# Masks written into PSUM by ScalarE ahead of the row scores, in a fused two-layer transformer kernel

**Trace summary.** One profiled execution on the slowest core, in us unless ns is written; L12 is line 12 of the kernel. 1 busy time (PEld: TensorE's weight loads), 2 busy tenths in 40 slices (PEclk: granted clock), 3 DMA queues, 4 the chain that ended last, 5 costly groups with the idle time before them and its releaser, 6 DMA issues.

```text
span 445.5 us, 14079 instructions
## 1 busy us (share of the span) xinstructions
PE 386.2 (87%) x5404; PEld 292.5 (66%) x5404; DVE 301.6 (68%) x1032; ACT 195.0 (44%) x399; POOL 115.3 (26%) x185
## 2 busy tenths in 40 slices
PE   2489969699999999999999899989998999794587
PEld 1446757576687658766877587758775777483466
DVE  8742552777877687768777777787768776757451
ACT  1305410364357434843484357435743554353124
POOL 3432010423222313231422151314122401140204
PEclk9857995999999999999999999999999999996579
DMA  4553273005100510051005200430033000000000
GB/s 149 72 130 126 44 111 142 4 16 63 33 15 10 67 37 15 0 67 39 13 0 57 49 1 13 49 57 0 13 42 42 0 15 3 2 8 5 0 1 13
DMA packets 24739, 16.96 MB, mean 38 GB/s; under 512 B 2688, under 2 KB 23424, under 8 KB 24704
## 3 DMA queue, kind: packets, MB, share of 16 engines
q1 hardware_dynamic: 21424, 14.00, 17.1%
q10 hardware_dynamic: 3280, 2.49, 3.4%
HBM read 9.02 MB, written 1.05 MB: 23 GB/s over the span
## 4 chain that ended last, share of the span: by engine, by line
PE 46%; issue 21%; DVE 16%; POOL 6%; DMA 4%; SPq 3%; ACT 2%; DVEq 1%; POOLq 0%; ACTq 0%
PE A L813 5%; PE A L810 4%; DMA K<-parts_s 4%; PE M L917 4%; PE O L832 3%; PE M L832 3%; PE F L992 3%; POOL l_rs_s L419 3%; DVE l_xn_s L1233 2%; PE M L960 2%; PE M L961 2%; PE A L790 2%; POOL inter L448 2%; PE F L873 2%; SPq L288 2%
## 5 line engine op out<-in xcount | busy, mean ns | idle before, releaser
L448 POOL TENSOR_TENSOR inter<-inter,cbs 128x256 f32<-128x256 f32 x64 | 44.4, 725 | 86.3 <-ACT cbs L616 85.5
L416 POOL TENSOR_TENSOR l_ve_s<-l_mv_s,eps 128x2 f32<-128x2 f32 x32 | 6.2, 195 | 159.6 <-DVE l_mv_s L1228 159.6
L1258 DVE TENSOR_REDUCE mx<-A 128x4 f32<-128x384 f32 x64 | 35.4, 554 | 15.8 <-PE A L790 15.4
L992 PE MATMUL F<-md_s,inter 128*128 128x128 f32 x288 | 42.7, 283 | 0.9 <-POOL inter L448 0.9
L543 ACT ACTIVATE PT<-A 128x512 f32<-128x512 f32 x64 | 36.9, 593 | 13.5 <-PE A L813 12.9
L992 PEld LDWEIGHTS F<-md_s,inter 128*128 128x128 f32 x288 | 37.6, 191 | 5.5 <-POOL inter L448 3.4
L917 PE MATMUL M<-PG,AT 128*128 128x128 f32 x256 | 36.3, 283 | 0.0
L1233 DVE TENSOR_SCALAR l_xn_s<-x_s,l_mv_s,l_rs_s 128x128 f32<-128x128 f32 x64 | 23.6, 411 | 16.8 <-POOL l_rs_s L419 16.7
L609 ACT ACTIVATE ga<-M 128x256 f32<-128x256 f32 x48 | 18.4, 382 | 34.9 <-PE M L961 34.9
L785 PE MATMUL A<-mask_s,identb 128*128 128x384 bf16 x64 | 23.2, 362 | 12.0 <-DMA K<-parts_s 8.7
L908 PE MATMUL F<-BV,G 128*128 128x512 f32 x64 | 33.0, 597 | 0.0
(11 more groups left out here) (243 smaller groups left out, 851.5 us busy)
## 6 DMA issues: line engine op xcount, KB each, us to landing
Q<-parts_s SPq DMA_DIRECT2D x40, 64.0 KB
K<-parts_s SPq DMA_DIRECT2D x34, 64.0 KB
x_s<-in_x SPq DMA_DIRECT2D x8, 128.0 KB, 2.4
ctxT_s<-in_ctxT SPq DMA_DIRECT2D x8, 128.0 KB, 2.5
ctxn<-in_ctx SPq DMA_DIRECT2D x8, 128.0 KB, 2.3
ctx_all<-in_ctxT SPq DMA_DIRECT2D x1, 1024.0 KB, 6.6
out<-y SPq DMA_DIRECT2D x8, 128.0 KB, 1.9
K<-parts_s ACTq DMA_DIRECT2D x14, 64.0 KB
```

The costliest lines, as they stand in the source:

```text
L448: pool.tensor_tensor(inter[:, c, :], inter[:, c, :], cbs[:, c % 4, :], ALU.mult)\
L992: last = pe.matmul(Y[:, P * t:P * t + P], inter[:, c, P * t:P * t + P], md[:, c, :], start=(c == 0 and t == 0), stop=(c == MC - 1), skip_g ...
L1258: v.tensor_reduce(mx[:, HG * hg:HG * hg + HG, t], A[(k + 1) % 2][:, 0:HG * KT] .rearrange("p (h c) -> p h c", c=KT), AX.X, ALU.max).then_i ...
```

**Old kernel.**

- time, median of 3: 445.44 us (443.4 to 445.69)
- the profiled execution: 447.23 us, span 445.5 us
- mean granted TensorE clock: 0.939 of full speed
- TensorE matmuls busy: 386.2 us, 87%
- VectorE busy: 301.6 us, 68%
- ScalarE busy: 195.0 us, 44%
- GpSimd busy: 115.3 us, 26%
- row mask products (64): 23.2 us busy, 362 ns each in the page's modelled durations
- row score products (1024): 24.3 us busy

**Reference program.**

```python
scores = jnp.einsum('bhnrd,bhncd->bhnrc', qb, kc)
...
band = (c >= r) & (c <= r + Bk)
valid = band[None] & ((b_idx > 0) | (c[None] >= Bk))
scores = jnp.where(valid[None, None], scores.astype(jnp.float32), neg_inf)
attn = jax.nn.softmax(scores, axis=-1).astype(q.dtype)
```

```python
g = jnp.einsum('nh,ehm->enm', x, w_gate)
u = jnp.einsum('nh,ehm->enm', x, w_up)
inter = jax.nn.silu(g) * u
y_e = jnp.einsum('enm,emh->enh', inter, w_down)
y = jnp.einsum('ne,enh->nh', combine, y_e)
```

**Change tried.** From batch 2 on, the mask of a row unit is copied by ScalarE from SBUF into the PSUM bank (`put_mask`), and the 16 score products accumulate on it. In place of the mask product a one-column product of zeros stands on TensorE, and the waits for the free bank move to ScalarE. Each copy gets a place in ScalarE's program. `values_proj` opens its PSUM bank only with its first product. On TensorE the gate and up products of chunk 4 go ahead of row unit 2. Units of batches 0 and 1 keep the mask product.

```diff
@@ -58,7 +58,7 @@
 
 COUNT = {"x_in": 16, "ctxT_in": 16, "ctx_in": 16, "qk_rows": 16 * 2 * len(COMBOS), "max_rows": 32, "out_st": 16,
          "xres": 1, "xnT_ps": 1, "xnT_sb": 1, "qk_ps": 1, "qk_sb": 4, "split_r": 1, "split_mid": 1, "parts": 1,
-         "v_ps": 1, "v_sb": 1, "s_ps": 8, "rowmax": 8, "maxT_ps": 1, "max_hi": 1, "max_lo": 1,
+         "v_ps": 1, "v_sb": 1, "s_ps": 8, "mask_in": 8, "rowmax": 8, "maxT_ps": 1, "max_hi": 1, "max_lo": 1,
          "st_ps": 8, "probs": 8, "pv_ps": NB, "rden": 2, "o_div": 2, "op_ps": 1, "x1": 1, "x1_kept": 1,
          "q1_max": 1, "q1_clip": 1, "q1_rec": 1, "q1_s": 1, "q1_inv": 1, "q1_big": 2, "q1_int": 1, "q1T_ps": 1, "q1b_ps": 1,
          "q1T_sb": 1, "q1b_sb": 1, "h_ps": 2, "h_sb": 2, "c_mid": HC, "c_left": HC, "c_all": HC, "th": 2, "silu": 2,
@@ -130,6 +130,7 @@
         ident, identb, ones = sb("ident", [P, P]), sb("identb", [P, P], BF16), sb("ones", [P, P])
         mask_s = sb("mask_s", [P, T, KT], BF16)
         mask_t = sb("mask_t", [P, 2, WIN], BF16)
+        none = sb("none", [P, 1], BF16)
         denom = sb("denom", [P, HG, HG * D0])
         pick = sb("pick", [96, EC, 2, M1], BF16)
         mhalf, eps = sb("mhalf", [P, T]), sb("eps", [P, T])
@@ -235,7 +236,7 @@
         N_SUMS = 16 * 2
         N_MOE = 16 * (len(MOE_LOADS) + 1)
 
-        FILLS = ["mhalf", "eps", "pad", "ident", "identb", "mask_s", "mask_t", "K", "K_empty", "denom", "ones",
+        FILLS = ["mhalf", "eps", "none", "pad", "ident", "identb", "mask_s", "mask_t", "K", "K_empty", "denom", "ones",
                  "cparts"] + ["denom_own"] * HG + ["V", "pick"]
         CONSTS = ["ident", "identb"] + ["mask_s"] * 10 + ["mask_t"] * 3 + ["pick"] * PARTS
 
@@ -616,18 +617,40 @@
                 nc.scalar.activation(cbs[:, 2 * (k % 2):2 * (k % 2) + 2, :].rearrange("p c s -> p (c s)"), CB[k % 2], ACT.Copy)\
                     .then_inc(sem["cb_sb"], 1)
 
-            def moe(b):
-                for c in range(2, AHEAD):
-                    experts(b, c)
+            def put_mask(b, k):
+
+                if k == 0:
+                    have(act, "probs", b - 1)
+                elif k == 1:
+                    have(act, "v_sb", b)
+                else:
+                    have(act, "rowmax", b, k - 2)
+                nc.scalar.activation(A[(k + 1) % 2][:, 0:HG * KT].rearrange("p (h c) -> p h c", c=KT),
+                                     mask_s[:, k // 4:k // 4 + 1, :].broadcast_to([P, HG, KT]), ACT.Copy)\
+                    .then_inc(sem["mask_in"], 1)
+
+            def moe(b, rows):
+                def mask(k):
+                    if rows is not None:
+                        put_mask(rows, k)
+
+                experts(b, 2)
+                experts(b, 3)
+                mask(2)
+                experts(b, 4)
+                mask(3)
                 have(act, "cT_ps", b)
                 have(act, "cb_ps", b - 1)
                 nc.scalar.activation(cT[:, :], MB[2][0:96, 0:P].bitcast(BF16), ACT.Copy).then_inc(sem["cT_sb"], 1)
                 weights(b, 0)
                 weights(b, 1)
+                mask(4)
                 for c in range(AHEAD, MC):
                     experts(b, c)
                     if c in (AHEAD, AHEAD + 2):
                         weights(b, (c - AHEAD) // 2 + 2)
+                    if c < MC - 1:
+                        mask(c)
                 nc.scalar.preload_act_table_set("exp_and_others")
 
             nc.scalar.preload_act_table_set("exp_and_others")
@@ -699,12 +722,15 @@
                     tokens4(t - 1)
                 if stage1:
                     gram_values(t, 3)
+                if nxt:
+                    put_mask(t + 1, 0)
+                    put_mask(t + 1, 1)
                 if stage2:
                     logits(t - 1)
                     experts(t - 1, 0)
                     experts(t - 1, 1)
                 if stage2:
-                    moe(t - 1)
+                    moe(t - 1, t + 1 if nxt else None)
 
             front(0)
             proj(0)
@@ -759,7 +785,7 @@
                 have(pe, "probs", b - 1)
                 for n in range(NB):
                     last = pe.matmul(A[0][:, P * n:P * n + P], ctxT[:, WIN * n:WIN * n + KEYS], wv,
-                                     start=True, stop=True)
+                                     start=(n == 0), stop=True, skip_group_check=True)
                 last.then_inc(sem["v_ps"], 1)
 
             def qk_proj(b):
@@ -775,15 +801,20 @@
                 for k in range(first, last):
                     t, hg = k // 4, k % 4
                     bank = A[(k + 1) % 2]
-                    if k == 0:
-                        have(pe, "qk_sb", b)
-                        have(pe, "probs", b - 1)
-                    elif k == 1:
-                        have(pe, "v_sb", b)
+                    if not isinstance(b, int) or b >= 2:
+
+                        have(pe, "mask_in", b - 2, k)
+                        pe.matmul(bank[:, 0:1], identb[:, :], none[:, :], start=False, stop=False, skip_group_check=True)
                     else:
-                        have(pe, "rowmax", b, k - 2)
-                    pe.matmul(bank[:, 0:HG * KT], identb[:, :], mask_s[:, t:t + 1, :].broadcast_to([P, HG, KT]),
-                              start=True, stop=False, skip_group_check=True)
+                        if k == 0:
+                            have(pe, "qk_sb", b)
+                            have(pe, "probs", b - 1)
+                        elif k == 1:
+                            have(pe, "v_sb", b)
+                        else:
+                            have(pe, "rowmax", b, k - 2)
+                        pe.matmul(bank[:, 0:HG * KT], identb[:, :], mask_s[:, t:t + 1, :].broadcast_to([P, HG, KT]),
+                                  start=True, stop=False, skip_group_check=True)
                     for h in range(HG):
                         for j in range(P // QT):
                             q0 = P * t + QT * j
@@ -1005,8 +1036,8 @@
                 gate_up(b, 2)
                 scores(1)
                 gate_up(b, 3)
+                gate_up(b, 4)
                 scores(2)
-                gate_up(b, 4)
                 scores(3)
                 turn_weights(b)
                 gate_up(b, 5)
@@ -1485,6 +1516,7 @@
 
                 put("mhalf", mhalf[:, :], -0.5)
                 put("eps", eps[:, :], LN_EPS)
+                put("none", none[:, :], 0.0)
                 put("pad", ctxT[:, 0:WIN], 0.0)
                 put("ident", ident[:, :], 0.0)
                 put("identb", identb[:, :], 0.0)
```

**Outcome.** Run time went up by 6.1%.

The changed kernel takes 473.14 us (median of 10 runs, 468.68 to 478.08), the kernel before 445.56 us (440.97 to 450.02). The ratio is 1.061, with a 95% interval of 1.055 to 1.067: 27.6 us slower between the medians. The profiled execution has a span of 472.3 us against 445.5.

A forecast was written before the change was run, and what follows sets the result against it. TensorE was taken to bind the stage; late masks (+0.5, +1.5, +1.1 us) less 1.3 us of saved products gave about +2.0 us per iteration, +12 us over six, hence 457 us, 80% range 449 to 463.

The forecast's parts named there:

- waits of 1.5 us at unit 4 and 1.0 to 1.1 us at unit 5: TensorE's row units 4 and 5: masks land late behind ScalarE's weight copies, stalling 1.5 and 1.0 to 1.1 us per iteration.
- The smaller terms: Per iteration in the experts: about +0.5 us for late masks 0, 1 and 3, at most 1.3 us back from shorter products.
- 0.5 us for routing weights that come late to TensorE: Copies 0 and 1 precede the logits' tanh on ScalarE; about 0.5 of their 0.8 us arrive; mask 3 about as late.
- The 0.16 us that a shorter product gives back: TensorE's mask product takes about 0.16 us in the chain; eight give back at most 1.3 us per iteration.
- The terms as written: Sum per iteration: +0.5, +1.5, +1.1, less 1.3 and with small overlaps, about +2.0 us.
- six iterations: +12 us: Whole kernel: the per-iteration loss of about 2.0 us, taken over six iterations, adds 12 us.
- TensorE's idle time before unit 0 wouldn't absorb the delay: Before unit 0: the delay passes on, as 8.18 us of row spreading hang on key scores; 1.46 us idle absorbs none.
- The strongest way to the other side: Masks 4 and 5 copied early enough, 1.0 to 1.3 us per iteration kept: 438.5 us; faster by over 0.5% given 0.09.

**Why the prediction missed.**

The direction was forecast, the size was not: 457 us (449 to 463) against 473.1. The forecast took mask products off TensorE, put ScalarE copies of the mask in their place, and added up, per iteration, the time that TensorE would wait for copies less the time that it would save; this sum times six was the answer. The main cause of the loss is where the mask copies stand in ScalarE's program. The copies for row units 4 and 5 are behind copies of routing weights that finish only when TensorE is already at the unit. With these two copies moved ahead, and nothing else, the kernel took 453.6 us instead of 473.1.

- Where the copies would be late, and by how much, was read rightly for units 4 and 5. Forecast were waits of 1.5 us at unit 4 and 1.0 to 1.1 us at unit 5, masks 6 and 7 in time; an iteration of the changed kernel with full clock has 1.43 and 1.16 us, and none at 6 and 7. The waits alone, put into the kernel before without any copy, cost 14.7 us.
- The smaller terms came out partly by luck. The forecast had 0.5 us for routing weights that come late to TensorE, as copies 0 and 1 delay the tanh ahead of them, and for copy 3. In an iteration of the changed kernel with full clock throughout, TensorE doesn't wait for the routing weights; its 0.41 us at unit 3 are all copy 3. The 0.16 us that a shorter product gives back was read from the chain of waits as the whole mask product's price. The product takes 0.26 us from start to start and the one-column product that stays 0.10 (from the trace of either kernel), so 0.16 is right as the difference. The terms as written add up to +1.8 and not +2.0 per iteration. The three iterations with full clock took 1.7, 2.2 and 2.2 us more than before, 2.0 on average.
- The step that failed is the last one, "six iterations: +12 us", which took all work to run at the clock and at the transfer times of the kernel before. The waits at full clock do come to 12 us in the trace; the spans differ by 26.8. Two terms were missing: half clock, 6.7 us in the trace, and transfers that land later, ahead of the first row unit and at the start, 8.1 us.
- The first missing term is TensorE's clock. In three of six iterations of the changed kernel it fell to half for 3 to 7 us, in two of them 1.0 and 1.3 us behind unit 4, which had waited 1.43 us, and in one 2 us behind a wait of 1.65 us for the rows; those iterations took 3.8 to 4.5 us more than before, the others 1.7 to 2.2. With the same waits but zero products put into them and into the wait for the rows, the experts ran at full clock and the kernel took 465.2 us instead of 473.1: 8.0 us, or 10 by the ratios to the kernel before (1.038 and 1.061). The kernel before had one wait of up to 1.46 us in the experts of an iteration and full clock; the changed one has three or four more behind it, and the forecast had no term for what such idle time does to the clock.
- The second missing term is not in the mask work at all. The change declares a two-byte tensor in the middle of the on-chip memory, and that moves every later tensor by 32 bytes. The forecast had no term for that line of the diff. The kernel before with this line alone took 453.4 us instead of 445.0 between the medians, and about 6 us more by the ratio (1.013, 1.007 to 1.020). Loads of x landed after 3.6 us and not 2.4, and from the issue of the last row transfer to the first row unit it took 8.3 to 9.3 us where the kernel before has 7.4 to 8.2, in the five iterations where that unit waits for it. With all copies placed early, declaring the tensor last instead brought 453.1 us down to 446.4.
- That TensorE's idle time before unit 0 wouldn't absorb the delay was right. With the waits alone in the kernel before, the experts of the six iterations took 13.4 us more and the whole span 13.3.
- The strongest way to the other side, copies early enough and 1.0 to 1.3 us per iteration kept, did not come about in the changed kernel. With the copies placed early and the tensor out of the way the kernel took 446.4 us, level with the kernel before (ratio 1.002, 0.998 to 1.006). The gain of the shorter products is used up: unit 3 waits 1.0 us for its copy in each of the six iterations, since its bank comes free only inside VectorE's routing chain, and two of them have half clock behind this wait.

The terms overlap, as half clock was seen behind waits for masks and behind waits for late rows alike: 14.7 us by the waits alone, about 6 by the shifted addresses alone, and some 7 of the 27.6 that neither shows by itself. Further half clock and the copies' own 0.49 us in the waits are likely parts of it; how it divides was not measured. Nor was it measured which of the moved tensors matters. The page "DMA: Bandwidth & Descriptors" of the Trainium skill, section "How a descriptor splits into AXI transactions", says that where a descriptor doesn't start on a 256-byte boundary, its first transaction starts at the boundary below it, and the bytes in between are fetched for nothing. No run shows that this is what costs here. The load of x fetches from HBM, which didn't move, and only writes to the tensor that went from address 99072 to 99104; and the tensor from which the rows are spread started on no multiple of 256 before the change either (120448, then 120480). The moved tensors named here lay on multiples of 64 before and do not after. The runs show that the shift costs, not by which mechanism.

**What to carry to other kernels.**

When work moves to an engine that is less than half busy, its worth hangs on the slot that it gets in that engine's program: look up what stands right ahead of it, and when that can run at the earliest, and compare with the time at which the waiting engine gets there. Price a new wait of TensorE not only by its length, but ask as well whether its granted clock survives the idle time that the stage then has. Declare a new small tensor behind all others, and compare transfer landing times between the profile pages; a change of addresses alone moved this kernel by 1.3%. Padding the tensor was not tried.

**What the runs showed of the hardware.**

A shift of all later tensors by 32 bytes, with no instruction changed, made 128 KB loads land after 3.6 us and not 2.4, and cost 1.3% of the time (0.7 to 2.0%). With the tensor declared behind all others they landed after 2.2 us.

Filling a wait paid here: 45 products of zeros per iteration, which compute nothing, made the changed kernel 8.0 us faster between the medians, as the granted clock stayed at 1.00 over the experts instead of 0.50 in parts of three iterations.

Whether a given wait costs the clock varies at nearly the same length: with all copies early, waits of 1.54, 1.62 and 1.64 us before unit 0 were followed by half clock, those of 1.52 and 1.29 were not, and in the kernel before with the tensor added one of 1.74 us was not.
